# Tables and rows of a two-axis convolution made in four parts of 32 channels, three of them during the products

## The chip, the cores and the metric

The kernel runs on one core of a Trainium2 chip (eight cores, two dies). The metric is the device time of one execution in microseconds. PE is TensorE, DVE VectorE, ACT ScalarE, POOL GpSimd, SP SyncE, which issues the DMAs here.

## The reference, cut

For 2 images of 128 channels of 256x256, float32, the input is normalised in groups of four channels, convolved along both axes with kernels of 512 taps (256 forward, 256 backward) that come from 64 complex modes per channel, and added to itself.

```python
dt = jnp.exp(log_dt); dtA = dt[:, None] * A                      # A, C complex, (128, 64)
K = C * (jnp.exp(dtA) - 1.0) / A
vand = jnp.exp(dtA[:, :, None] * jnp.arange(L))                  # (128, 64, 256)
k = 2.0 * jnp.einsum('chn,hnl->chl', K, vand).real               # (2, 128, 256): forward, backward
...
y = irfftn(rfftn(gn(x)) * k1f * k2f)[..., :L1, :L2] + gn(x) * D  # k1 along rows, k2 along columns
out = x + y
```

## The kernel before, in words

**The rows.** Each channel and axis has a row of 512 taps. The powers of the modes are split as position = 32a + b, with 8 values of a and 32 of b. `tab` holds 40 tables of 128 modes x 256 (two axes of 128 channels): turns (lines 416, 553, 863), their rounding and fraction (871 to 874), sine (564), modulus by exponential (551, 557), product (885, 441, 461). The mode factors `kc` are worked out on POOL (lines 401 to 435). The eight coarse tables times the factors, plus the same with real and imaginary halves exchanged by PE (736), give `g_b` (905, 909). For each channel and axis a small float32 matmul (749) with 32 columns of weights and 16 moving columns sums over the modes; eight transposes per direction (757) put the channels on partitions, and DVE and ACT scale the rows to two float16 parts, high and low (928 to 937). They go to DRAM (`v_rows`), and come back as `W` (load_w, line 307): for a group of four channels 16 rows, each shifted by two from partition to partition, a Toeplitz matrix of 1 MB.

**The products.** The loop has 128 pairs: 32 groups x 2 images x 2 halves of two channels. A step j does the first product of pair j+1 (line 690, 24 matmuls into `z_ps`) and the second of pair j (line 706, 24 into `y_ps`). ACT makes `u_sb` and `xh` three pairs ahead (606, 612), POOL `xl` (507) and the residual `t_sb` (512); ACT and DVE turn `z_ps` into `zh` and `zl` (620, 951), DVE adds the result to `t_sb` (965) and takes bn_stats of x twelve pairs ahead (806). Every fourth step has the statistics of a group: sums on PE (669), root on ACT (577, 580), reciprocal on DVE (817), a Newton step on POOL (476 to 498).

**The order.** All of it is written out by hand; each engine runs its list in order and waits on counting semaphores. Steps -1 to 15 and the last 16 are unrolled, the rest is a loop over bodies of 16. SP's list (lines 337 to 352), per unit of one image and group: wait and load x eight units ahead, wait and store the unit before, and in every second unit wait for the second products of the last group and load the next W. `y_bc` is the factor that takes the scales back out; it goes through DRAM (lines 327 and 330). All tables, all rows and the factor are made before step 0.

Of the kernel before, what the change touches and what calls it, by code (L numbers as in the profile page):

```python
# [11 lines left out]
I32 = mybir.dt.int32  # L36
# [8 lines left out]
LOW, HIGH = 32, 8  # L45
U_SCALE = 64.0
# [16 lines left out]
BODY = 16  # L63
# [3 lines left out]
def conv_block(nc, x, D, A_re, A_im, C_re, C_im, log_dt, out):  # L67
# [3 lines left out]
    v_dram = nc.dram_tensor("v_rows", [C, 4, 2 * L], F16, kind="Internal")  # L71
    y_dram = nc.dram_tensor("y_factor", [2, C // 2], F32, kind="Internal")

    ctx = ExitStack()
    with ctx:
# [6 lines left out]
        def sem(name):  # L82
            return ctx.enter_context(nc.semaphore(name))


        x_lo = sb("x_lo", [P, 4, GC, 2 * L])
# [15 lines left out]
        d_grp = sb("d_grp", [P, 2, GC])  # L102
        u_coef = sb("u_coef", [P, 4, 2, 2])
        t_coef = sb("t_coef", [P, 4, 2, 2, GC])
        y_grp = sb("y_grp", [P, 4, GC])
# [3 lines left out]
        phase = sb("phase", [P, 1])  # L109


        gen = ExitStack()
        whole = sb("whole", [P, 2, HIGH, 2 * P], where=gen)
        mod_hi = sb("mod_hi", [P, HIGH, 2 * P], where=gen)
        srcs = sb("srcs", [P, 14, 2, N], where=gen)
        a_in = sb("a_in", [P, 2, 2, N], where=gen)
        c_in = sb("c_in", [P, 2, 2, 2, N], where=gen)
        ldt = sb("ldt", [P, 2], where=gen)
# [11 lines left out]
        kw = sb("kw", [P, 12, 2 * N], where=gen)  # L130
        kc = sb("kc", [P, 6, 2, 2 * N], where=gen)
        mod_lo = sb("mod_lo", [P, LOW, 2 * P], where=gen)
        tab = sb("tab", [P, LOW + HIGH, 2 * P], where=gen)


        g_a = whole
        g_b = mod_lo[:, 16:32, :].rearrange("p (c a) h -> p c a h", c=2)
        gb = whole[:, 0, 0:4, :].rearrange("p t h -> p (t h)").rearrange("p (h c a) -> p h c a", c=2, a=HIGH)
        H2 = C // 2
        g32 = tab[0:H2, 24:32, :].rearrange("p t h -> p (t h)").rearrange("p (r m) -> p r m", r=4)  # L140
        v16 = tab[0:H2, 32:40, :].rearrange("p t h -> p (t h)").bitcast(F16).rearrange(
            "p (r l m) -> p r l m", r=4, l=2)
        gabs = tab[0:H2, 18:20, :].rearrange("p t h -> p (t h)")
        l1 = sb("l1", [H2, 4], where=gen)
        rl1 = sb("rl1", [H2, 4], where=gen)
        yf = sb("yf", [H2, 2], where=gen)
        gen.close()


        u_sb = sb("u_sb", [P, 4, 4, 2, P])  # L150
        xh = sb("xh", [P, 4, 4, 2, P], F16)
        xl = sb("xl", [P, 4, 4, 2, P], F16)
        t_sb = sb("t_sb", [P, 4, GC, 2 * L])
        x_hi = sb("x_hi", [P, 4, GC, 2 * L])
        zh = sb("zh", [P, 2, 4, 2, P], F16)
        zl = sb("zl", [P, 2, 4, 2, P], F16)


        genp = ExitStack()
        p_turn = pb("p_turn", [P, 4, 512], where=genp)  # L160
        p_mode = pb("p_mode", [P, C // 2, 2 * HIGH], where=genp)
        p_kturn = p_mode[:, :, :].rearrange("p h m -> p (h m)")
        genp.close()
        genq = ExitStack()
        p_rows = pb("p_rows", [C // 2, 2, HIGH, P], where=genq)
        genq.close()
# [3 lines left out]
        warm_ps = pb("warm_ps", [P, 512])  # L170


        s_ldt = sem("log_dt_loaded")
        s_a = sem("a_loaded")
        s_c = sem("c_loaded")
        s_dbc = sem("d_broadcast")
        s_const = sem("constants_ready")
        s_phase = sem("phase_ready")
        s_st = sem("first_squares_cleared")
        s_v = sem("vector_chain")  # L180
        s_tau = sem("tau_ready")
        s_em = sem("em_ready")
        s_k = sem("mode_factor_chain")
        s_den = sem("denominator_ready")
        s_rden = sem("reciprocal_ready")
# [7 lines left out]
        s_mod = sem("moduli_ready")  # L193
        s_turns = sem("scalar_turns_ready")
        s_pturns = sem("pool_turns_ready")
        s_whole = sem("whole_turns_ready")
        s_frac = sem("fractions_ready")
        s_sine = sem("sines_ready")
        s_tab = [sem(f"tables_ready_axis{a}") for a in range(2)]
        s_ptab = sem("pool_tables_ready")  # L200
        s_fpool = sem("pool_fractions_ready")
        s_swap = sem("exchanged_in_psum")
        s_ga = sem("g_a_ready")
        s_g = sem("g_ready")
        s_mode = sem("mode_sums_in_psum")
        s_gb = sem("mode_sums_in_sbuf")
        s_rows = sem("rows_in_psum")
        s_g32 = sem("rows_in_sbuf")
        s_g32b = sem("backward_rows_in_sbuf")
        s_hi = sem("v_hi_ready")  # L210
        s_l1 = sem("absolute_sums_ready")
        s_l1v = sem("vector_absolute_sums_ready")
        s_rl1 = sem("scales_of_v_ready")
        s_yf = sem("y_factor_ready")
        s_v16 = sem("v_rows_ready")
        s_vout = [sem(f"v_rows_stored{e}") for e in range(2)]
        s_yout = sem("y_factor_stored")
        s_wfirst = sem("first_toeplitz_half_loaded")
        s_mean1 = sem("group1_means_in_psum")
        s_ybc = sem("y_factor_broadcast")  # L220


        x_loaded = [sem(f"x_loaded{i}") for i in range(8)]
        w_loaded = [sem(f"w_loaded{i}") for i in range(2)]
# [10 lines left out]
        dg_done = sem("d_group_done")  # L235
        coef_done = sem("coef_done")
        y_done = sem("y_group_done")
# [8 lines left out]
        y_free = sem("y_banks_free")  # L246

        block = ctx.enter_context(nc.Block())

        TURNS = PAIRS // BODY

        def exists(it, j):

            return not isinstance(it, int) or 0 <= BODY * it + j < PAIRS

        def least(value):

            return max(value, 0) if isinstance(value, int) else value

        def x_tile(v):

            return x_lo[:, v] if v < 4 else x_hi[:, v - 4]

        def run_steps(eng, step):
            for j in range(-1, BODY):  # L270
                step(0, j)
            with eng.Fori(1, TURNS - 1) as it:
                for j in range(BODY):
                    step(it, j)
            for j in range(BODY):
                step(TURNS - 1, j)

        v_view = g32[:, :, :].rearrange("p (e x) (d a b) -> p e x d a b", e=2, d=2, a=HIGH)

        def row_parts(c):  # L280

            for a in range(2):
                dst = v_view[:, :, a, c, :, :].rearrange("p e a b -> p a e b")
                if c == 0:
                    dst = dst[:, ::-1, :, ::-1]
                yield dst, p_rows[:, c, :, 64 * a:64 * a + 64].rearrange("p a (e b) -> p a e b", e=2)

        @block.sync
        def _(sp):
            with nc.allow_non_contiguous_dma(reason="two numbers per channel"):  # L290
                for a in range(2):
                    sp.dma_start(ldt[:, a:a + 1], log_dt[a].rearrange("(h o) -> h o", o=1)).then_inc(s_ldt, 16)
            for a in range(2):
                sp.dma_start(a_in[:, 0, a, :], A_re[a]).then_inc(s_a, 16)
                sp.dma_start(a_in[:, 1, a, :], A_im[a]).then_inc(s_a, 16)
# [4 lines left out]
            def load_x(v, g):  # L300
                sp.dma_start(x_tile(v), x_v[v % 2, g]).then_inc(x_loaded[v], 16)
# [10 lines left out]
            for v in range(1, 4):  # L312
                load_x(v, v // 2)
# [686 lines left out]
```

## Time and profile before

| | us |
|---|---|
| median of 3 runs | 812.06 |
| lowest, highest | 809.97, 812.57 |
| the profiled execution: span, first to last instruction | 811.9 |

The profile is of one execution, and its span is the nearest there is to that execution's own time. The page gives busy time per engine, the chain that ended last and the costliest groups of instructions; the trace behind it is asked for instructions in order of time, the chain in order of time, busy time by stretch, and DMA landings. In a row of instructions the columns are: start, busy time of the row's instructions together, engine, line, operation, out<-in, shape, count, and in brackets the idle time before and what ended it.

### The profile page before, as it was taken

The page shows a single profiled execution, that of the slowest core. Times are in us where ns is not written, and L with a number is a line of the kernel's source. Part 1 is how long each engine was busy: PE and PEld are TensorE (multiplying, and loading weights), DVE is VectorE, ACT ScalarE, POOL GpSimd, SP SyncE. Part 2 cuts the span into 40 slices and gives each one's busy share as a digit, 9 for nine tenths or more (in the row PEclk, how much of TensorE's full clock was granted, in tenths as well). Part 3 has the DMA queues.
Part 4 walks back from the last instruction along what each step waited for, and adds up shares of the span by engine and source line. Part 5 has one row for each costly group of instructions (what it writes and reads, how often), then busy time and mean ns, then how long its engine had stood idle before and what let it go on. Part 6 is the DMA issues. An engine that isn't in the chain of part 4 may idle for free.

```text
span 811.9 us, 18918 instructions
## 1 busy us (share of the span) xinstructions
PE 729.7 (90%) x6776; PEld 639.4 (79%) x6776; DVE 590.7 (73%) x970; ACT 508.4 (63%) x682; POOL 600.0 (74%) x795
## 2 busy tenths in 40 slices
PE   0046757999999999999999999999999999999997
PEld 0026636888888888888888888888888888888886
DVE  7969974777777777777777777777777777776454
ACT  3940174776667666666677677666776666766661
POOL 4999064877777777778887777877777777778780
PEclk9996577999999999999999999999999999999999
DMA  6000058877777777778887778877777877764443
GB/s 229 1 0 2 14 157 246 277 232 252 254 246 246 250 246 246 245 240 257 259 258 244 241 244 255 257 237 242 240 242 239 252 251 244 243 195 150 144 142 138
DMA packets 136245, 169.59 MB, mean 209 GB/s; under 512 B 4752, under 2 KB 70544, under 8 KB 136208
## 3 DMA queue, kind: packets, MB, share of 16 engines
q1 hardware_dynamic: 136208, 169.10, 66.2%
q8 instruction: 23, 0.38, 0.2%
q14 instruction: 14, 0.11, 0.0%
HBM read 101.45 MB, written 67.63 MB: 208 GB/s over the span
## 4 chain that ended last, share of the span: by engine, by line
PE 86%; POOL 7%; DVE 4%; DMA 2%; issue 1%; ACT 1%; SPq 0%; POOLq 0%; DVEq 0%
PE z_ps L690 42%; PE y_ps L706 41%; POOL tab L389 2%; PE p_mode L749 1%; DMA W<-v_rows 1%; POOL tab L416 1%; POOL kc L389 1%; DVE tab L885 1%; POOL whole L389 1%; POOL kw L389 1%; PE p_rows L757 0%; PE st_ps L669 0%; POOL srcs L389 0%; DVE mod_lo L909 0%; DVE tab L936 0%
## 5 line engine op out<-in xcount | busy, mean ns | idle before, releaser
L690 PE MATMUL z_ps<-W,xh 128*128 128x256 f16 x2048 | 346.0, 274 | 7.5 <-DMA W<-v_rows 7.5
L706 PE MATMUL y_ps<-W,zh 128*128 128x256 f16 x2048 | 345.5, 273 | 0.5 <-DVE t_sb L965 0.5
L507 POOL TENSOR_TENSOR xl<-u_sb,xh 128x1024 f16<-128x1024 f32 x128 | 273.4, 2136 | 42.2 <-ACT xh L612 42.0
L951 DVE SCALAR_TENSOR_TENSOR zl<-z_ps,zh 128x512 f16<-128x512 f32 x256 | 164.8, 686 | 181.5 <-ACT zh L620 181.5
L690 PE MATMUL z_ps<-W,xl 128*128 128x256 f16 x1024 | 279.3, 273 | 0.0
L706 PE MATMUL y_ps<-W,zl 128*128 128x256 f16 x1024 | 277.5, 271 | 0.0
L620 ACT ACTIVATE zh<-z_ps 128x1024 f16<-128x1024 f32 x128 | 130.9, 1023 | 163.9 <-PE z_ps L690 163.8
L690 PEld LDWEIGHTS z_ps<-W,xh 128*128 128x128 f16 x2048 | 199.4, 98 | 34.1 <-DMA W<-v_rows 7.2
L706 PEld LDWEIGHTS y_ps<-W,zh 128*128 128x128 f16 x2048 | 196.7, 96 | 28.5 <-DVE zl L951 0.8
L965 DVE SCALAR_TENSOR_TENSOR t_sb<-y_ps,y_grp,t_sb 128x512 f32<-128x512 f32 x256 | 179.3, 741 | 1.6 <-PE y_ps L706 1.6
L612 ACT ACTIVATE xh<-u_sb 128x1024 f16<-128x1024 f32 x128 | 135.3, 1057 | 4.0
L706 PEld LDWEIGHTS y_ps<-W,zl 128*128 128x128 f16 x1024 | 101.6, 99 | 12.7
L690 PEld LDWEIGHTS z_ps<-W,xl 128*128 128x128 f16 x1024 | 101.0, 99 | 12.6
L512 POOL TENSOR_SCALAR t_sb<-x_lo,t_coef 128x512 f32<-128x512 f32 x128 | 98.2, 777 | 0.0
L512 POOL TENSOR_SCALAR t_sb<-x_hi,t_coef 128x512 f32<-128x512 f32 x128 | 97.8, 775 | 0.0
L478 POOL TENSOR_TENSOR nw<-r 128x2 f32<-128x2 f32 x32 | 6.3, 196 | 112.3 <-DVE r L817 112.3
L806 DVE BATCH_NORM_STATS2 bst<-x_hi 128x6 f32<-128x512 f32 x128 | 81.4, 678 | 10.8 <-DMA x_hi<-in_x 10.8
L606 ACT ACTIVATE u_sb<-x_lo,u_coef 128x1024 f32<-128x1024 f32 x64 | 85.5, 1336 | 3.8 <-POOL u_coef L497 3.8
L606 ACT ACTIVATE u_sb<-x_hi,u_coef 128x1024 f32<-128x1024 f32 x64 | 85.4, 1335 | 0.0
L806 DVE BATCH_NORM_STATS2 bst<-x_lo 128x6 f32<-128x512 f32 x128 | 83.7, 697 | 0.0
L577 ACT ACTIVATE ve<-st_ps,eps_gn 128x2 f32<-128x2 f32 x32 | 8.4, 262 | 51.7 <-PE st_ps L669 51.7
L749 PE MATMUL p_mode<-mod_lo,tab 128*32 128x16 f32 x512 | 24.1, 252 | 12.6 <-DVE mod_lo L909 12.6
(128 smaller groups left out, 401.9 us busy)
## 6 DMA issues: line engine op xcount, KB each, us to landing
out<-t_sb SPq DMA_DIRECT2D x63, 1024.0 KB, 5.6
x_lo<-in_x SPq DMA_DIRECT2D x32, 1024.0 KB, 5.4
x_hi<-in_x SPq DMA_DIRECT2D x32, 1024.0 KB, 5.4
W<-v_rows SPq DMA_DIRECT2D x31, 1032.0 KB, 8.3
W<-v_rows SPq DMA_DIRECT2D x2, 516.0 KB, 7.7
out<-t_sb SPq DMA_DIRECT2D x2, 512.0 KB, 2.8
v_rows<-tab SPq DMA_DIRECT2D x2, 256.0 KB, 3.0
c_in<-in_L_conv_C_re SPq DMA_DIRECT2D x2, 64.0 KB, 2.1
```

The costliest lines, as they stand in the source:

```text
L389: return pool.tensor_tensor(out, a, b, op)
L507: pool.tensor_tensor(xl[:, jj % 4], u_sb[:, jj % 4], xh[:, jj % 4], ALU.subtract).then_inc(xl_done, 1)
L512: ins = pool.tensor_scalar(t_sb[:, v % 4, c, :], x_tile(v)[:, c, :], t_coef[:, k, 0, b, c:c + 1], t_coef[:, k, 1, b, c:c + 1], ALU.mult, A ...
L606: act.activation(u_sb[:, jj % 4], x_tile(v)[:, c:c + 2, :].rearrange("p c (s q t) -> p (c s) t q", s=2, t=2), ACT.Identity, bias=u_coef[:, ...
L612: act.activation(xh[:, jj % 4], u_sb[:, jj % 4], ACT.Copy).then_inc(xh_done, 1)
L620: act.activation(zh[:, z], z_ps[:, z].rearrange("p i (a r t) -> p (i a) t r", a=2, t=2) [:, :, ::-1, ::-1], ACT.Copy, scale=Z_SCALE).then_ ...
L690: ins = pe.matmul(z_ps[:, jj % 2, i, L * t:L * t + L], u[:, jj % 4, 2 * i + s, t, :], W[:, w, row + half, s:s + L], start=n_mm == 0, stop= ...
L706: ins = pe.matmul(y_ps[:, i, L * s:L * s + L], z[:, j % 2, 2 * i + t, s, :], W[:, w, row + half, t:t + L], start=n_mm == 0, stop=n_mm == 5)
L749: ins = pe.matmul(p_mode[q:q + 32, hs, :], tab[:, HIGH:, a * P + h], g_b[:, :, :, a * P + h], start=True, stop=True)
L806: dve.bn_stats(bst[:, q, u, c + i, :], x_tile(v)[:, c + i, :]).then_inc(bn_done, 1)
L951: ins = dve.scalar_tensor_tensor(zl[:, k, :, s, :], z_v[:, :, 1 - s, ::-1], Z_SCALE, zh[:, k, :, s, :], ALU.mult, ALU.subtract)
L965: dve.scalar_tensor_tensor(t_v, y_v, y_grp[:, k, c:c + 1], t_v, ALU.mult, ALU.add).then_inc(y_free, 1)
```

## The change

Only 32 channels (`CH`) are made before step 0; the other three parts are made during the products, each in a turn of 32 steps, by `tables(c, r)` on every engine, r the step within the turn. The tables have 40 x 2 x 32 columns, `ang` for angles, exponents and moduli, `osc` for turns and sines, in three pieces of 8, 16 and 16 entries. Angles and exponents are one two-input operation per piece on broadcast operands. The modulus is added in the exponent table; rounding and fraction are on DVE; for later parts exponents, products, the first factor and the sum are on POOL. The rows are transposed by DVE (`rows_out`), all scaling is on DVE (`row_scales`), and the factor is spread by one PE matmul (`y_factor`) in place of the trip through DRAM. The mode factors move from POOL to DVE. The first two units' statistics are taken on ACT, from whole units. The parameters come packed in two arrays, so two DMAs bring them in place of ten, and the eight first x tiles are loaded at once. All 128 steps are unrolled. In a step j, `tables` stands after the split of pair j+3 on POOL, between that split and `z_hi(j+1)` on ACT, between the two products on PE, and between `sums(j+12)` and `z_lo(j+1)` on DVE. `both_sums` becomes separate sums for the first three groups, and `mean_sum(1)` and `dev_sum(1)` come ahead of the first product on PE.

```diff
+CH = 32
+PIECES = ((0, HIGH), (HIGH, HIGH + LOW // 2), (HIGH + LOW // 2, ENT))
...
         def _(sp):
+            sp.dma_start(a_in[:, :], params).then_inc(s_par, 16)
...
+            def store_rows(c):
+                sp.wait_ge(g_vhi, 2 * c + 2)
+                sp.wait_ge(g_vlo, 2 * c + 2)
+                for a in range(2):
+                    sp.dma_start(v_dram.ap()[CH * c:CH * c + CH, a].rearrange("h l m -> h (l m)"),
+                                 v16[CH * a:CH * a + CH, :, :].rearrange("h l m -> h (l m)")).then_inc(g_vout, 16)
...
+            for U in range(2, 8):
+                load_x(U)
+            store_rows(0)
+            sp.wait_ge(g_vout, 32)
+            sp.dma_start(W[:, 0, 0:8, :], w_rows(0, 0, 8)).then_inc(w_first, 16)
...
+            for U in range(UNITS):
+                if U + 8 < UNITS:
+                    sp.wait_ge(u_done, 2 * U + 2)
+                    sp.wait_ge(t_done, 2 * U + 2)
+                    load_x(U + 8)
+                if U:
+                    sp.wait_ge(y_done, 4 * U)
+                    sp.dma_start(out_v[(U - 1) % 2, (U - 1) // 2], t_sb[:, (U - 1) % 4, :, :]
+                                 ).then_inc(stored[(U - 1) % 4], 16)
+                if U % (TURN // 2) == 12 and U // (TURN // 2) + 1 < NCHUNK:
+                    store_rows(U // (TURN // 2) + 1)
+                if U % 2 == 0 and U and U // 2 + 1 < G:
+                    sp.wait_ge(s2_done, 4 * U)
+                    if (U // 2 + 1) % (CH // GC) == 0:
+                        sp.wait_ge(g_vout, 32 * ((U // 2 + 1) // (CH // GC)) + 32)
+                    load_w(U // 2 + 1)
...
         def _(pool):
+            def tables(c, r):
+                if r == 9:
+                    exponents(c, 0)
+                elif r == 10:
+                    exponents(c, 1)
+                elif r == 12:
+                    exponents(c, 2)
+                elif r == 15:
+                    products(c, 0)
+                elif r == 16:
+                    products(c, 1)
+                elif r == 18:
+                    products(c, 2)
+                elif r == 19:
+                    part_a(c, 0)
+                elif r == 20:
+                    part_a(c, 1)
+                elif r == 21:
+                    part_sum(c, 0)
+                elif r == 22:
+                    part_sum(c, 1)
...
         def _(act):
+            def tables(c, r):
+                if r == 9:
+                    sines(c, 0)
+                    sines(c, 1)
+                elif r == 10:
+                    sines(c, 2)
+                elif r == 13:
+                    moduli(c, 0)
+                    moduli(c, 1)
+                elif r == 14:
+                    moduli(c, 2)
...
         def _(pe):
+            def mode_sums(c, a):
+                pe.wait_ge(g_tab, 3 * c + 3)
+                pe.wait_ge(g_sum, 2 * c + 2)
+                for h in range(CH):
+                    ins = pe.matmul(gen_ps[32 * a:32 * a + 32, 2 * HIGH * h:2 * HIGH * h + 2 * HIGH],
+                                    osc[:, HIGH:, a, h], g_a[:, :, :, a, h], start=True, stop=True)
+                ins.then_inc(g_mode, 1)
...
+            def tables(c, r):
+                if r == 18:
+                    exchange(c)
+                elif r == 23:
+                    mode_sums(c, 0)
+                elif r == 24:
+                    mode_sums(c, 1)
+                elif r == 28:
+                    y_factor(c)
...
         def _(dve):
+            def tables(c, r):
+                if r < 3:
+                    angles(c, r)
+                elif r < 6:
+                    whole_turns(c, r - 3)
+                elif r < 9:
+                    fractions(c, r - 6)
+                elif r == 19:
+                    part_b(c, 0)
+                elif r == 20:
+                    part_b(c, 1)
+                elif r == 25:
+                    rows_out(c)
+                elif r == 26:
+                    row_scales(c)
+                elif r == 29:
+                    y_scales(c)
```

## Rows read from the trace of the kernel before

**Rows 1.** The page: the span, and the chain that ended last by engine.

```profile
span 811.9 us, 18918 instructions
...
PE 86%; POOL 7%; DVE 4%; DMA 2%; issue 1%; ACT 1%; SPq 0%; POOLq 0%; DVEq 0%
```

**Rows 2.** Stretches: window, its length, busy PE, PEld, DVE, ACT, POOL, PEclk, DMA, GB/s.

```profile
87.00:99.00 12.00, 12.00 (x257) 11.96 (x257) 11.69 (x18) 0.91 (x1) 0.00 (x0) 0.50 0.01 3
230.00:430.00 200.00, 200.00 (x1826) 177.00 (x1824) 148.52 (x255) 137.29 (x178) 152.85 (x215) 1.00 0.76 244
```

**Rows 3.** The chain in order of time, 400 to 425 us: start, length, what.

```profile
400.27 2.64 PE z_ps L690 x24
402.91 2.65 PE y_ps L706 x24
405.55 0.12 PE st_ps L669 x2
```

**Rows 4.** Instructions in order of time, 0 to 130 us.

```profile
3.31 0.17 DVE L789 TENSOR_SCALAR wk<-ldt 128x2 f32<-128x2 f32 x1 [2.22 <-DMA ldt<-in_L_conv_log_dt]
...
14.33 1.51 PE L721 MATMUL p_turn<-ident,srcs 128*128 128x128 f32 x6 [14.33 <-DVE srcs L843]
...
20.83 0.28 DVE L851 SCALAR_TENSOR_TENSOR em<-wk,em 128x128 f32<-128x128 f32 x1
...
23.95 1.31 DVE L873 TENSOR_SCALAR whole<-tab 128x2048 f32<-128x2048 f32 x1
25.29 2.44 DVE L874 TENSOR_TENSOR tab<-tab,whole 128x2048 f32<-128x2048 f32 x1
...
57.77 1.98 PE L736 MATMUL p_turn<-tab,swap 128*128 128x512 f32 x4 [1.70 <-POOL tab L389]
...
59.16 1.28 ACT L630 ACT_TABLE_LOAD   x1
...
86.92 12.06 PE L749 MATMUL p_mode<-mod_lo,tab 128*32 128x16 f32 x256 [6.01 <-DVE mod_lo L909]
...
104.51 0.68 DVE L922 TENSOR_REDUCE l<-tab 64x1 f32<-64x512 f32 x1 [1.60 <-ACT tab L639]
...
106.60 1.41 DVE L936 SCALAR_TENSOR_TENSOR tab<-tab,rl 64x512 f16<-64x512 f32 x2
...
110.99 0.37 SPq L324 DMA_DIRECT2D W<-v_rows  x1
...
114.93 0.38 PE L690 MATMUL z_ps<-W,xh 128*128 128x256 f16 x2 [0.40 <-DMA W<-v_rows]
...
127.18 0.61 PE L690 MATMUL z_ps<-W,xh 128*128 128x256 f16 x2 [7.08 <-DMA W<-v_rows]
```

**Rows 5.** Two short stretches: columns as in rows 2.

```profile
65.00:67.00 2.00, 0.00 (x0) 0.00 (x0) 2.00 (x1) 0.00 (x0) 2.00 (x2) 0.72 0.00 0
130.00:131.00 1.00, 1.00 (x8) 0.73 (x7) 0.00 (x0) 0.00 (x0) 0.00 (x0) 0.63 1.08 360
```

**Rows 6.** Instructions in order of time, DVE and POOL, steps around 405 us.

```profile
404.08 1.29 DVE L951 SCALAR_TENSOR_TENSOR zl<-z_ps,zh 128x512 f16<-128x512 f32 x2 [1.12 <-ACT zh L620]
405.29 1.40 DVE L965 SCALAR_TENSOR_TENSOR t_sb<-y_ps,y_grp,t_sb 128x512 f32<-128x512 f32 x2
406.61 1.27 DVE L806 BATCH_NORM_STATS2 bst<-x_lo 128x6 f32<-128x512 f32 x2
...
410.41 2.14 POOL L507 TENSOR_TENSOR xl<-u_sb,xh 128x1024 f16<-128x1024 f32 x1
```

**Rows 7.** SP's issue of a W load in the loop, and the landings of line 308.

```profile
407.53 0.37 SPq L308 DMA_DIRECT2D W<-v_rows  x1
...
DMA to landing us min/median/max: 8.0/8.3/10.8
```

**Rows 8.** Instructions in order of time, DVE, two products of tables beside POOL.

```profile
59.18 2.91 DVE L885 TENSOR_TENSOR tab<-tab,mod_lo 128x1024 f32<-128x1024 f32 x1 [0.39 <-ACT tab L564]
...
68.67 12.26 DVE L885 TENSOR_TENSOR tab<-tab,mod_lo 128x1024 f32<-128x1024 f32 x1
```

More of the change, by code:

```diff
@@ L245, in conv_block @@
         s2_done = sem("second_product_done")
-        y_free = sem("y_banks_free")
+        y_done = sem("results_done")
         block = ctx.enter_context(nc.Block())
[L255 to L276, printed above, removed]
@@ L288, in _, with high @@
+        def high(buf):
+            return buf[:, 0:HIGH, :, :]
+        swapped = gen_ps[:, :].rearrange("p (e a h) -> p e a h", e=HIGH, a=2)
+        mode_rows = gen_ps[0:2 * CH, :].rearrange("p (h m) -> p m h", m=2 * HIGH)
         @block.sync
         def _(sp):
[L290 to L295, printed above, removed]
@@ L535, in _ @@
+            newton(0)
+            pool.wait_ge(s_kturn, 1)
+            for n in range(3):
+                split(n)
+            newton(1)
+            for j in range(PAIRS):
+                if j and j % 4 == 0 and j // 4 + 1 < G:
+                    newton(j // 4 + 1)
+                split(j + SPLIT_LEAD)
+                if j // TURN + 1 < NCHUNK:
+                    tables(j // TURN + 1, j % TURN)
         @block.scalar
         def _(act):
+            junk = u_sb[:, 0:2].rearrange("p k c t q -> p (k c t q)")
@@ new lines, in _ @@
+            deviation(1)
+            root(1)
+            z_hi(0)
+            for j in range(PAIRS):
+                if j and j % 4 == 0 and j // 4 + 1 < G:
+                    root(j // 4 + 1)
+                if j == 2:
+                    deviation(2)
+                split(j + SPLIT_LEAD)
+                if j // TURN + 1 < NCHUNK:
+                    tables(j // TURN + 1, j % TURN)
+                z_hi(j + 1)
+                if j and j % 4 == 0 and j // 4 + 2 < G:
+                    deviation(j // 4 + 2)
@@ new lines, in _ @@
+            mean_sum(1)
+            dev_sum(1)
+            first_product(0)
+            for j in range(PAIRS):
+                if j and j % 4 == 0 and j // 4 + 1 < G:
+                    if j // 4 + 2 < G:
+                        both_sums(j // 4 + 2)
+                    else:
+                        dev_sum(j // 4 + 1)
+                first_product(j + 1)
+                if j // TURN + 1 < NCHUNK:
+                    tables(j // TURN + 1, j % TURN)
+                second_product(j)
+                if j == 1:
+                    mean_sum(2)
@@ new lines, in _, with both @@
+            k2, k3, k4, k5 = (kw[:, i, :] for i in range(2, 6))
+            def both(row):
+                return row.unsqueeze(1).to_broadcast([P, 2, 2 * N])
+            dve.wait_ge(s_k, 10)
+            chain(dve.reciprocal(k2, k2))
+            dve.wait_ge(s_sin, 1)
+            dve.tensor_tensor(k3, sinh[:, :], sinh[:, :], ALU.mult)
+            dve.tensor_tensor(k5, ep[:, :], sin1[:, :], ALU.mult)
+            dve.tensor_tensor(kc[:, 4], kc[:, 4], both(k2), ALU.mult)
+            chain(dve.tensor_tensor(kc[:, 5], kc[:, 5], both(k2), ALU.mult))
@@ new lines, in _ @@
+            for n in range(4, 8):
+                sums(n)
+            y_scales(0)
+            for n in range(8, 10):
+                sums(n)
+            root_reciprocal(1)
+            for n in range(10, 12):
+                sums(n)
+            z_lo(0)
+            for j in range(PAIRS):
+                sums(j + STAT_LEAD)
+                if j and j % 4 == 0 and j // 4 + 1 < G:
+                    root_reciprocal(j // 4 + 1)
+                if j // TURN + 1 < NCHUNK:
+                    tables(j // TURN + 1, j % TURN)
+                z_lo(j + 1)
+                results(j)
```

1082 lines of the change are left out of this document (476 added, 606 removed).

## The prediction

> **What bounds the kernel now.** I read the page first, for the span and the chain that ended last: TensorE holds 86% of the chain, and POOL and VectorE share most of the rest [rows 1]. The split by stretches says where that rest lies: from 230 to 430 us PE is busy in every microsecond at the full clock, while VectorE, ScalarE and POOL are idle for a quarter of it or more; from 87 to 99 us it is busy too, but at half the clock and with the small mode sums [rows 2]. So there are two stages. In the loop PE is the bound: the chain in order of time is one product of 24 matmuls after the other, 2.64 and 2.65 us each, so 5.29 us for a step of two products [rows 3]. Before the loop the time is a chain through all engines that builds the rows. The first product starts at 114.93, the second only at 127.18 after 7.08 us of waiting for W [rows 4], and from there the stream to the end takes 811.9 - 127.2 = 684.7 us. What the change takes out ahead of that stream is gained; what it puts into PE's stream, or makes PE wait for, is lost.
>
> **The opening.** Only 32 of 128 channels are made ahead, 2560 elements of a partition instead of 10240. I follow the new chain (VectorE for most of it).
> 1. Parameters to the sources of the turns: same work, one DMA instead of two first: 14 us as now (VectorE from 3.31 to PE's transposes at 14.33 [rows 4]).
> 2. The second exponential ends at 21.1 now, with a reciprocal of about 1 us in it that is moved: 20.
> 3. Angles, fractions, exponents: two-input operations, 2.44 us for 2048 elements, and the rounding 1.31 for 2048 [rows 4]: 3 x 3.0 + 1.6 = 10.6, to 30.6. The sines and exponentials of ScalarE run beside it, with two table loads of 1.28 [rows 4].
> 4. The mode factors, on POOL until now, come to VectorE: some 17 operations, at 0.28 for 128 elements [rows 4] and up to half as much again for 256, with the reciprocal: 6, to 36.6. Eight transposes and two copies follow, about 3, to 39.7; the products of the tables (3.0) lie beside them.
> 5. Two parts, a sum, on half tables: six operations of 0.6: 43.3.
> 6. A quarter of the mode sums: 12.06 us for half of them now [rows 4], so 6.0 at half the clock: 49.3.
> 7. A block transpose of 64x512, which the trace doesn't show (below 0.35, above 1.3; I take the 0.68 of the reduction over the same shape), the reduction itself, small operations, and four scalings of half rows at about half of 0.7 each [rows 4]: 3.5, to 53.
> 8. Rows to DRAM and the first half of W back: between VectorE's last row at 108.0 and the load's issue 3.0 us passed, and 3.9 from there to the product [rows 4]: with one more DMA 7.4, to 60.4. The statistics of group 1, which PE now sums ahead of its first product, need eight bn_stats of 0.64 [rows 6] and a round through ScalarE after step 7: 61.
>
> So the first product starts at **61** (57 if the small steps overlap, 66 if they stretch). The eight x loads now queued first, 8.4 MB, are through by about 40 us at the page's rates. The small y-factor transfers go. The end without anything else: 61 + 2.65 + 684.7 = **748.4**, 63.5 less.
>
> **Added to PE in the loop**, three times: an exchange, 0.9 (1.98 for two [rows 4]); mode sums of 64 channel-axis pairs, 128 records. At half the clock they take 6.0; if they halve at the full clock 3.0; I take 4.0, since PE enters them at the full clock, as the products around them run. The sum for the y factor is like the 0.12 of the statistics [rows 3], say 0.2. Together 5.1, three times **15.3** (12 to 21). The Trainium skill, "TensorE: Matmul & The Clock Gate", section "Wait — 56ns, not 53.3ns?", says small matmuls never start less than about 25 ns apart; by it the sums would take an estimated 3.2 and this term 12.9. No row here shows small matmuls at the full clock.
>
> **Added to SP: a wait with a load behind it.** SP stores a part's rows within its turn for unit 12 of 16, and the W load of the group after next stands behind. Count from the end of the second product of step 25 (r = 25). PE wants that W (pairs 28 to 31) after two more products, at 5.3. VectorE comes to the row scales of step 26 late: the result of step 25, the bn_stats of step 26, with the transpose and reduction of step 25 ahead of both, bring it to about 2.5. Scaling takes 2 alone and up to 4 beside POOL, so rows are ready at 5.2. Two stores are issued, 1.0, then the load, at 6.3. Today the same load is issued 2 us after the step begins that leaves three steps for it (at 407.53, the step's first product at 405.67 by [rows 3]), and lands in 8.0 to 10.8, median 8.3, behind a store of 1 MB [rows 7]. Here the queue is empty: 3.9 for half a W [rows 4] gives about 6.2 for a whole one. Landing at 12.5, so PE waits **7.2** (4.3 with everything early, 11.3 with 8.3 and contention). Then the clock: after today's wait of 7.08 PE ran at half clock from 127.18 until about 130.75, in the window from 130 to 131 at a mean of 0.63 [rows 4, 5], so 1.8 us were lost. 9.0 a time, **27.0** in all.
>
> **Added to VectorE**, steps 0 to 8 of each part: nine operations, 3.0 + 1.6 + 3.0 = 7.6 us. It has (200 - 148.5)/200 x 5.29 = 1.36 us a step free [rows 2], 12.2 in nine, and results end 2.3 us before PE's next second product wants the bank (406.0, the first of the pair from 405.29 [rows 6], against 408.3 by the pieces of [rows 3]). It fits if POOL doesn't hold it up. Where it did: 2.91 for a 1024-element product that is 1.2 by the 2.44 for 2048, and once 12.26 [rows 8]. In the loop POOL's two-input subtraction runs 2.14 of each 5.29 us [rows 6]. I take 1.0 a part, **3.0** (0 to 37, below).
>
> The Trainium skill, "SBUF — State Buffer", section "Who interferes with whom", says that VectorE with two SBUF inputs and POOL lock each other out for a whole instruction. By that rule each operation waits for at most one of POOL's; the 2.91 agrees, the 12.26 doesn't.
>
> **Added to POOL**, steps 9 to 22: 15 us of two-input products by 2.14 for 1024, beside 1.25 us a step free [rows 2], 17.4 in all. It fits, but the last five steps carry 6.4, and PE's sums wait for the last: 0.8 (0 to 3), **2.4**. **ScalarE** gets four table loads (5.1) and 5 us of functions in steps 9 to 16, with 1.66 free a step by [rows 2] and the 2.9 us by which the low part (ready at 405.37) precedes its product at 408.3 [rows 3, 6]: nothing. Without that cover it would be 1 to 2 us a part. Unrolled steps and fewer small copies: nothing, since PE has no gap to fill; a straight program could cost fetches, but the steps from 130 us to the loop are unrolled already.
>
> Sum: 748.4 + 15.3 + 27.0 + 3.0 + 2.4 = **796.1**, 15.8 below the span. The span of 811.9 stands 0.2 below the median of the runs, 812.06, so I take it for the time.
>
> **Rivals.**
> - *W isn't late.* If the rows are ready two steps earlier than I count, PE waits for nothing: 796.1 - 27.0 = 769. For it: only order, no amount of work, causes the wait. Against: the rows of step 26 can't be ready before 3, and half a W took 3.9 to land [rows 4]. Chance 0.12.
> - *VectorE and POOL hold each other up, and it is slower.* Place: the nine operations of steps 0 to 8. If each waits for one subtraction of 2.14, the part needs 7.6 + 19.3 = 26.9 against 12.2 + 2.3 of cover: 12.4 us, three times 37, in the place of the 3.0: 830. It decides from a mean wait of 1.47 us, where (7.6 + 13.2 - 14.5) x 3 = 19 eats what is left of the gain. For it: the 12.26. Against: POOL has its subtraction on for only 40% of a step. Chance 0.15. This is what the rule on the lock allows at worst.
> - *The clock falls around the sums.* With PE idle from 65 to 67 us it fell (mean 0.72) [rows 5], and 12 us of sums never raised it [rows 2]. If both pieces of each part run low and cost 1.8 after each: 2.0 + 3.6, three times 16.8: 813, no change. Against: each piece lies between dense products. Chance 0.12.
> - *The opening isn't shorter.* It is a chain of latencies; at a first product from 76 it would be 811. Against: the long pieces go by size. Chance 0.05.
>
> **The numbers.** My case, 0.56, has its own range of 783 to 811, from the bounds above. About 0.3% is what a measurement of this kernel can tell from no change, so faster is below 809.6 and slower above 814.5. Faster: 0.52 of my case, 0.12, and 0.06 from the low sides of the others: 0.70. Same: 0.12, mostly the clock's case. Slower: 0.18, mostly the second rival. 772 to 826 leaves out some 0.08 below and 0.10 above.
>
> **What would show it.** Right: a first product near 61, three idle stretches of PE of 5 to 10 us ended by a W load, ahead of pairs 28, 60 and 92, each followed by a few microseconds at half clock; sums of 1.5 to 3 us twice per part; PE busy elsewhere. Wrong: no such waits (first rival), PE waiting for VectorE's results or low parts in steps 0 to 8 (second), half clock from step 23 on (third), or a first product after 70 (fourth).

## The result and the profile after

| | us |
|---|---|
| before, median of 4 runs beside the changed kernel | 812.32 (809.97 to 814.1) |
| after, median of 4 runs | 830.96 (825.83 to 832.55) |
| ratio | 1.0215, interval 1.0195 to 1.0235 |
| forecast | 796 (772 to 826), slower 0.18 |

The changed kernel is 2.1% slower. The forecast had the wrong sign, and the time lies above its range. The four runs of the changed kernel lie between 825.83 and 832.55, and the granted clock falls as the span grows (0.971 at 824.0, 0.958 at 830.8); the profile is of a run near the top, so a few microseconds between two single spans can be the clock's alone.

First the page of the changed kernel: the span, and the chain by engine, against [rows 1].

```profile
span 830.5 us, 17185 instructions
...
PE 60%; DVE 13%; POOL 13%; issue 6%; ACT 5%; DMA 2%; SPq 0%; POOLq 0%; ACTq 0%; DVEq 0%
```

PE's share of the chain falls from 86% to 60%: other engines now set the end in places. Where that is, the stretches tell (columns as in [rows 2]).

```profile
45.00:49.00 4.00, 4.00 (x68) 4.00 (x68) 0.00 (x0) 3.97 (x4) 2.77 (x2) 0.50 0.01 4
230.00:430.00 200.00, 187.65 (x1684) 162.68 (x1684) 144.46 (x243) 128.03 (x163) 153.54 (x179) 0.96 0.69 214
400.00:405.00 5.00, 5.00 (x27) 3.48 (x26) 0.75 (x1) 0.00 (x0) 0.00 (x0) 0.50 0.02 3
408.00:412.00 4.00, 4.00 (x61) 3.80 (x59) 1.29 (x2) 3.90 (x9) 3.58 (x9) 1.00 0.48 178
434.00:437.00 3.00, 3.00 (x16) 2.10 (x15) 0.00 (x0) 0.00 (x0) 0.00 (x0) 0.50 1.04 405
```

From 230 to 430 us, where PE had no idle microsecond [rows 2], it is idle for 12.4 now, and the granted clock is 0.96. The other four windows are for the clock: opening sums at the half level (1.2 GHz), products behind the first loop sums (400 to 405) at the half level, the second piece of loop sums (408 to 412) at the full one (2.4 GHz), products behind a wait for W (434 to 437) at the half level. What PE waited for, in all, how often, and the longest:

```profile
PE z_ps L622 <- DMA W<-v_rows: 18.5, 3, 6.2
...
PE y_ps L638 <- DVE t_sb L771: 10.0, 9, 2.1
...
PE gen_ps L658 <- POOL g_a L333: 3.4, 3, 1.2
```

The three waits for W were forecast. Of the nine waits of second products (y_ps) for a result to leave its bank, six were not: two belong to VectorE's steps 0 to 8, which had a price, and one stands ahead of the last product, as in the kernel before. Here is a whole part's end, in the chain in order of time:

```profile
394.45 1.24 POOL g_a L333
395.68 0.14 issue
395.82 4.34 PE gen_ps L658 x64
400.16 5.23 PE y_ps L638 x24
...
408.27 4.30 PE gen_ps L658 x64
412.57 4.29 PE y_ps L638 x24
...
424.66 0.83 DVE v L812 x2
425.49 1.16 DVE v L816 x2
...
426.72 0.33 SPq L271
427.09 0.42 SPq L271
427.56 5.98 DMA W<-v_rows
433.58 5.30 PE z_ps L622 x24
```

POOL's last sum ends, 64 records of mode sums (32 matmuls, as before two records each) take 4.34 us, and the product behind them 5.23 instead of 2.65 [rows 3]. Again sums of 4.30 and a product of 4.29. Then VectorE scales the rows, SP issues two stores and the load of W, the load takes 5.98, and the product behind it runs at half clock for 5.30. Last the instructions in order of time: the opening, and the stretch around step 10 of the second part made in the loop.

```profile
41.11 8.29 PE L658 MATMUL gen_ps<-g_a,osc 128*32 128x16 f32 x128 [0.29 <-DVE g_a L933]
...
63.09 0.38 PE L622 MATMUL z_ps<-W,xh 128*128 128x256 f16 x2
...
317.17 1.28 ACT L485 ACT_TABLE_LOAD   x1
318.46 1.76 ACT L485 ACTIVATE osc<-osc,phase_2pi 128x512 f32<-128x512 f32 x2
320.13 1.00 ACT L537 ACTIVATE zh<-z_ps 128x1024 f16<-128x1024 f32 x1
321.17 1.29 DVE L758 SCALAR_TENSOR_TENSOR zl<-z_ps,zh 128x512 f16<-128x512 f32 x2 [4.61 <-ACT zh L537]
322.37 1.40 DVE L771 SCALAR_TENSOR_TENSOR t_sb<-y_ps,y_bc,t_sb 128x512 f32<-128x512 f32 x2
323.26 0.38 PE L638 MATMUL y_ps<-W,zh 128*128 128x256 f16 x2 [1.39 <-DVE t_sb L771]
```

The first product starts at 63.09, against 61 forecast. At step 10 ScalarE loads a function table and makes two sines, and only then `zh`; VectorE stands idle for 4.61 until it can split `z_ps`. Behind that in its list is the result of the step before, which comes late too, and PE waits 1.39 for the bank that it empties.

**The accounts.** A product runs 2.65 us at full clock and nothing else stands in PE's stream; so the loss in the loop is PE's idle time, the excess of single products over 2.65, and the extra matmuls. A wait is counted here from 2.65 after the start of the product before, where the list above counts from the end of that product's last record, 0.16 later. Summed over the trace, beside the forecast:

| term | forecast | in the trace |
|---|---|---|
| first product | 61 | 63.1 |
| end without losses in the loop | 748.4 | 748.6 = 63.1 + 2.65 + 684.7 - 1.8 |
| mode sums, 6 pieces | 12.0 | 26.1 |
| exchanges and y factors | 3.3 | 4.4 (3 x 1.02 + 3 x 0.43) |
| waits for W | 21.6 | 19.0 (6.36, 6.32, 6.32) |
| half clock behind them | 5.4 | 8.5 |
| half clock behind mode sums | 0 | 8.0 (five of six pieces, 1.1 to 2.5) |
| half clock in step 10, once | 0 | 1.65 |
| ScalarE: waits in steps 10 and 14 | 0 | 9.3 (six waits, 1.30 to 2.28) |
| POOL: waits ahead of the first sums | 2.4 | 3.9 (1.31, 1.29, 1.32) |
| VectorE: steps 0 to 8 | 3.0 | 1.4 (first turn only) |
| losses in the loop | 47.7 | 82.3 |
| sum | 796.1 | 830.9, against a span of 830.5 |

The 1.8 in the second line is the half clock behind the wait for W that the kernel before had at its second product [rows 4, 5]; it was left in 684.7, and nearly made up for a first product 2.1 later than forecast.

### The profile page after: what moved, and what is told of

Its sections match the earlier page's. It is cut to its first block, busy times and chain, and to the rows that moved or that the text cites. A ratio compares the mean times of both kernels' runs of the same rounds, so it can differ in the third digit from the quotient of the medians.

```text
span 830.5 us, 17185 instructions
## 1 busy us (share of the span) xinstructions
PE 756.6 (91%) x6768; PEld 654.2 (79%) x6768; DVE 591.3 (71%) x1018; ACT 520.9 (63%) x664; POOL 593.3 (71%) x724
## 4 chain that ended last, share of the span: by engine, by line
PE 60%; DVE 13%; POOL 13%; issue 6%; ACT 5%; DMA 2%; SPq 0%; POOLq 0%; ACTq 0%; DVEq 0%
PE y_ps L638 27%; PE z_ps L622 27%; POOL xl L387 5%; PE gen_ps L658 4%; POOL t_sb L391 4%; DVE t_sb L771 3%; DVE zl L758 2%; ACT zh L537 2%; DMA W<-v_rows 2%; DVE bst L741 2%; POOL g_a L333 2%; POOL osc L333 1%; PE y_ps L645 1%; ACT u_sb L522 1%; DVE osc L787 1%
## 5 line engine op out<-in xcount | busy, mean ns | idle before, releaser
L622 PE MATMUL z_ps<-W,xh 128*128 128x256 f16 x2048 | 351.2, 276 | 18.5 <-DMA W<-v_rows 18.5
L638 PE MATMUL y_ps<-W,zh 128*128 128x256 f16 x2048 | 355.8, 278 | 10.0 <-DVE t_sb L771 10.0
L771 DVE SCALAR_TENSOR_TENSOR t_sb<-y_ps,y_bc,t_sb 128x512 f32<-128x512 f32 x256 | 180.6, 742 | 38.8 <-PE y_ps L638 38.5
L391 POOL TENSOR_SCALAR t_sb<-x_sb,t_coef 128x512 f32<-128x512 f32 x256 | 207.0, 819 | 0.0
L522 ACT ACTIVATE u_sb<-x_sb,u_coef 128x1024 f32<-128x1024 f32 x128 | 170.6, 1333 | 13.7 <-POOL u_coef L377 13.2
L741 DVE BATCH_NORM_STATS2 bst<-x_sb 128x6 f32<-128x512 f32 x248 | 157.6, 678 | 0.0
L658 PEld LDWEIGHTS gen_ps<-g_a,osc 128*32 128x32 f32 x512 | 33.8, 167 | 6.3 <-issue 6.3
L658 PE MATMUL gen_ps<-g_a,osc 128*32 128x16 f32 x512 | 34.4, 220 | 3.7 <-POOL g_a L333 3.4
L333 POOL TENSOR_TENSOR osc<-osc,ang 128x1024 f32<-128x1024 f32 (+1 forms) x9 | 18.0, 2002 | 0.0
L744 DVE BATCH_NORM_AGGREGATE st<-bst 128x2 f32<-128x24 f32 x62 | 16.4, 264 | 2.1
```

The source lines that it names most:

```text
L333: return pool.tensor_tensor(out, a, b, op)
L391: ins = pool.tensor_scalar(t_sb[:, U % 4, c, :], x_sb[:, U % 8, c, :], t_coef[:, kk, 0, b, c:c + 1], t_coef[:, kk, 1, b, c:c + 1], ALU.mul ...
L522: act.activation(u_sb[:, n % 4], x_pair(n).rearrange("p c (s q t) -> p (c s) t q", s=2, t=2), ACT.Identity, bias=u_coef[:, kk, 1, b:b + 1] ...
L622: ins = pe.matmul(z_ps[:, n % 2, i, L * t:L * t + L], u[:, n % 4, 2 * i + s, t, :], W[:, g % 2, row + half, s:s + L], start=n_mm == 0, sto ...
L638: ins = pe.matmul(y_ps[:, i, L * s:L * s + L], z[:, n % 2, 2 * i + t, s, :], W[:, w, row + half, t:t + L], start=n_mm == 0, stop=n_mm == 5)
L658: ins = pe.matmul(gen_ps[32 * a:32 * a + 32, 2 * HIGH * h:2 * HIGH * h + 2 * HIGH], osc[:, HIGH:, a, h], g_a[:, :, :, a, h], start=True, s ...
```

## The experiments

**The theory** was that three causes add up: SP's stores ahead of a load of W; mode sums in runs to the same 32 output columns, which cost twice what those by turns do and leave the clock low; and ScalarE's tables ahead of `zh`. **The rivals**: the price of the sums follows the clock, not their order; the runs pay for moving operands 4 bytes apart; the clock alone costs most of it; the unrolled program or the opening costs something that the accounts put elsewhere. Each edit stands against the changed kernel unless it says the kernel before.

**1. The rows stored behind the load of W, not ahead of it.**

```diff
-                if U % (TURN // 2) == 12 and U // (TURN // 2) + 1 < NCHUNK:
-                    store_rows(U // (TURN // 2) + 1)
                 if U % 2 == 0 and U and U // 2 + 1 < G:
...
                     load_w(U // 2 + 1)
+                if U % (TURN // 2) == 12 and U // (TURN // 2) + 1 < NCHUNK:
+                    store_rows(U // (TURN // 2) + 1)
```

> SP issues the W load of the group after next first and only then waits for the part's rows. If that order is the whole cause of the three waits for W, the waits of 6.3 us and the half clock after each (2.7 us) go: 831 - 27 = 804 (797 to 810), and pairs 28, 60 and 92 start without idle time. Rival: the W load is late for another reason, or the wait moves to the load that needs the rows (pairs 32, 64, 96): idle time of 2 us or more there, and a time of 815 or more.

Measured: 804.56 (803.77 to 805.83), ratio to before 0.9903 (0.9886 to 0.992), span 802.7, 27.8 less than the 830.5 of the changed kernel's profile. No wait for W is left in the loop. The term was 19.0 + 8.5 = 27.5: shown. The clock behind the mode sums fell at all six pieces here, 10.4 in all against 8.0; step 10's 1.65 and 1.0 of the opening went.

**2. Mode sums by turns of the two column groups.**

```diff
-            def mode_sums(c, a):
+            def mode_sums(c, half):
...
-                for h in range(CH):
-                    ins = pe.matmul(gen_ps[32 * a:32 * a + 32, 2 * HIGH * h:2 * HIGH * h + 2 * HIGH],
-                                    osc[:, HIGH:, a, h], g_a[:, :, :, a, h], start=True, stop=True)
+                for h in range(CH // 2 * half, CH // 2 * half + CH // 2):
+                    for a in range(2):
+                        ins = pe.matmul(gen_ps[32 * a:32 * a + 32, 2 * HIGH * h:2 * HIGH * h + 2 * HIGH],
+                                        osc[:, HIGH:, a, h], g_a[:, :, :, a, h], start=True, stop=True)
```

> The mode sums of a part go to the two axes' output partitions by turns instead of 32 to one axis and then 32 to the other; the same matmuls in another order. If sums in a run to the same 32 output columns can't overlap their weight loads, a piece of 64 records takes 3.0 us or less instead of 4.35, and the falls of the clock after them become rarer: 8 us of sums and 0 to 8 of the clock less, 815 to 823. Rival: the price comes from the steps of 256 bytes in the tables or from the full work of the pass: pieces stay at 4.3, time 828 to 833.

Measured: 807.40 (807.26 to 809.52), ratio 0.9943 (0.9924 to 0.9962), span 805.7. That is more than was expected of it. The costliest groups of PE by line, first of the changed kernel, then of this one (busy time, mean of one, idle time before):

```profile
L658 PE MATMUL gen_ps<-g_a,osc 128*32 128x16 f32 x512 | 34.4, 220 | 3.7 <-POOL g_a L333 3.4 <-DVE g_a L933 0.3
```

```profile
L659 PE MATMUL gen_ps<-g_a,osc 128*32 128x16 f32 x512 | 18.0, 217 | 4.7 <-POOL g_a L333 3.4 <-DVE g_a L934 1.3
```

The same 512 records take 18.0 in place of 34.4, 35 ns a record against 67, while one takes as long as before (220 and 217 ns): by turns more of them overlap. The starts of single records show how. In a run one starts 64 to 68 ns after the other (piece from 408.20, changed kernel, behind its first); by turns they start in pairs, one to each group, 6 to 10 ns apart, and the next pair starts 64 to 66 ns after the pair before (piece from 393.28, this kernel, behind its first pair). So each group takes one record in some 65 ns, and two groups go side by side. Of the 24.8 between the spans, 12.5 are the loop's pieces (2.27 each), 4.5 an earlier first product (58.6), some 6.5 half clock that no longer occurs (only two of six pieces are followed by it, and step 10 is not), and 1.4 less half clock behind the waits for W. The expectation had 8 for the pieces and nothing for the opening.

**3. ScalarE makes `zh` first, then its tables.**

```diff
                 split(j + SPLIT_LEAD)
+                z_hi(j + 1)
                 if j // TURN + 1 < NCHUNK:
                     tables(j // TURN + 1, j % TURN)
-                z_hi(j + 1)
```

> ScalarE does its table work of a step after the high part of z instead of before it. If the waits of PE in steps 10 and 14 (4.0, 2.9 and 2.9 us in the three parts) come from the high part standing behind sines, exponentials and table loads, they go: 9 us less, 822 (818 to 825). Rival: the work then delays u and its high part of the next step, and PE waits for the first product's input instead: no change, 828 to 833.

Measured: 823.92 (823.14 to 825.17), ratio 1.0136 (1.0119 to 1.0153), span 823.4. What PE waited for:

```profile
PE y_ps L638 <- DVE t_sb L771: 1.6, 3, 0.9
```

Nine waits of 10.0 became three of 1.6; in steps 10 and 14 nothing is left but 0.2 twice a step later. So the order on ScalarE was the cause of 9 us. The time falls by 7.0, since a part is lost again: all six pieces of sums are followed by half clock here, 11.2 in all against 8.0.

**4. The kernel before, with its mode sums in runs.** Its sums go to two column groups by turns (`e = n % 2`); here to one for 32 matmuls, then to the other.

```diff
-                    hs, e = n // 2, n % 2
+                    hs, e = 32 * (n // 64) + n % 32, n // 32 % 2
```

> The kernel before, with its mode sums in runs of 32 to the same output columns, where they alternated between two. If alternation is what made them 47 ns a record, they go to about 65: each half of the sums takes 16.6 instead of 12.06 us, and since only the second half lies on the chain, the time grows by about 4.5 us, to 817. Rival: 47 ns stay and the time stays at 812.

Measured: 814.96 (814.08 to 815.59), ratio 1.0031 (1.002 to 1.0042). In order of time, PE:

```profile
68.82 32.02 PE L749 MATMUL p_mode<-mod_lo,tab 128*32 128x16 f32 x512 [4.98 <-DVE mod_lo L909]
```

62.5 ns a record at half clock, against 12.06 / 256 = 47 by turns [rows 4]. The order alone raises the price in the old kernel too. The sums are 8 us longer in all, but they fill the 6.01 of waiting that stood between their halves [rows 4]: they end at 100.84 instead of 98.98, and the first product starts at 116.98 instead of 114.93. That is why the time moves by only 2.4, less than expected.

**5. The changed kernel with neighbours far apart in a run.** The order within a run is 0, 16, 1, 17 and so on, so consecutive matmuls read and write 16 channels apart.

```diff
-                for h in range(CH):
+                for n in range(CH):
+                    h = CH // 2 * (n % 2) + n // 2
```

> The sums stay in runs of 32 to one axis and the same 32 output columns, but follow each other in the order 0, 16, 1, 17 and so on, so that the tables read by neighbours lie 64 bytes apart instead of 4. If the price of a run comes from the shared output columns, pieces of 64 records stay at 4.3 us and the time at about 831. Rival: it comes from neighbours' addresses; then the pieces fall towards the 2.3 us of the sums by turns, and the time to about 810.

Measured: 827.12 in a single run, beside 811.93 for the kernel before. By line:

```profile
L659 PE MATMUL gen_ps<-g_a,osc 128*32 128x16 f32 x512 | 34.3, 219 | 4.6 <-POOL g_a L333 3.4 <-DVE g_a L934 1.1
```

34.3 against 34.4: a distance of 4 bytes is not the cause. The span, 825.3, lies within those of the changed kernel's own runs (824.0 to 830.8). What the slow cases share and the fast ones don't is one column group for consecutive matmuls.

**6. Runs cut in two, with a product between.** Experiment 1, and each run of 4.35 as two of 2.2 (the second behind the second product).

```diff
-            def mode_sums(c, a):
+            def mode_sums(c, a, half):
...
-                for h in range(CH):
+                for h in range(CH // 2 * half, CH // 2 * half + CH // 2):
...
+            def tables_after(c, r):
+                if r == 23:
+                    mode_sums(c, 0, 1)
+                elif r == 24:
+                    mode_sums(c, 1, 1)
```

> The W load first, as in the first of these kernels (804.6), and the sums still in runs to one axis, but each piece of 4.35 us cut into two of 2.2 with a product between them: the same work. If the clock falls because one stretch of sums is long, the 10.4 us lost after them go: 794 (791 to 798). Rival: the clock answers to the weak work in all, or to the wait ahead of it, and 802 to 807 stays.

Measured: 798.15 (797.52 to 803.96), ratio 0.9812 (0.9796 to 0.9829), just above the range that was expected; the profiled execution has a span of 800.7, 2.0 below experiment 1's. In order of time, PE:

```profile
197.17 2.23 PE L658 MATMUL gen_ps<-g_a,osc 128*32 128x16 f32 x32 [1.06 <-POOL g_a L333]
...
203.74 2.26 PE L658 MATMUL gen_ps<-g_a,osc 128*32 128x16 f32 x32
```

Each piece still costs 70 ns a record, so the price of the sums stays. But half clock follows only the piece that PE had waited for: 1.66, 1.15, 1.66 behind the first of each part, nothing behind the other nine, 4.5 in place of the 10.4 of experiment 1. So the fall comes of long thin work (small matmuls, such as these sums), or of a wait and thin work together, not of thin work as such. Of the 5.9 gained, this execution loses most again: 1.65 to half clock behind a wait of 2.2 in a step 10, 0.7 to that wait, which is longer than in experiment 1, and some 1.2 to the larger number of pieces.

**7. Only the first part is made.** The other three parts are left out, and all groups use the first part's rows and factors, so the output is not the convolution of those groups.

```diff
-                if j // TURN + 1 < NCHUNK:
+                if False:
                     tables(j // TURN + 1, j % TURN)
...
-                sp.dma_start(W[:, g % 2, :, :], w_rows(g, 0, GC * 4)).then_inc(w_loaded[g % 2], 16)
+                sp.dma_start(W[:, g % 2, :, :], w_rows(g % (CH // GC), 0, GC * 4)).then_inc(w_loaded[g % 2], 16)
```

> Parts two to four are not made: the products of all 32 groups use the rows and factors of the first part, so the output is another. What is left is the opening and the stream of products. If the losses all lie in the making of the later parts, the span is about 749, the forecast's 748.4, and the time 751 (746 to 756). Rival: the unrolled steps or the new order of the stream cost something of their own: 760 or more.

Measured: 750.05 (749.89 to 750.35), ratio 0.9224 (0.9208 to 0.9239). The page, and the stretch that [rows 2] show of before:

```profile
span 748.0 us, 16207 instructions
```

```profile
230.00:430.00 200.00, 200.00 (x1826) 176.89 (x1825) 148.48 (x255) 136.46 (x178) 150.01 (x195) 1.00 0.79 245
```

PE is busy throughout again, with its very count of before (1826). So the short opening gives all that was forecast of it, the unrolled steps cost nothing, and the 82.5 us between the two spans lie in the making of the other three parts.

**8. The three edits of 1 to 3 together.**

> The three edits together: the W load before the wait for the rows, the mode sums by turns between the two axes, ScalarE's table work after the high part of z. If the three losses are separate, their gains add: 26.4 + 23.6 + 7.0 from 831.0, so 774 (770 to 780). Rival: they cover each other in part (the wait for W gave the other engines time to catch up), and 785 or more is left.

Measured: 771.91 (771.82 to 772.15), ratio 0.9492 (0.9476 to 0.9508), 59.0 below the changed kernel; the three alone gave 26.4 + 23.6 + 7.0 = 57.0. They add up. Left are, above all, three waits for POOL (1.39, 1.40, 1.46) and one fall of the clock, 1.66, behind one of them.

**9. The same, with the sums in quarters.** 32 records between every two products from the end of step 23 to step 25, the rows a step later, and their stores in SP's unit 13, which has no load of W.

```diff
+                if q % 2:
+                    ins.then_inc(g_mode, 1)
...
+            def tables_after(c, r):
+                if r == 23:
+                    mode_sums(c, 0)
+                elif r == 24:
+                    mode_sums(c, 2)
...
-                elif r == 25:
+                elif r == 26:
                     rows_out(c)
-                elif r == 26:
+                elif r == 27:
                     row_scales(c)
```

> As all three, and the sums in four pieces of a quarter, between every two products from the end of step 23 on, rows one step later, rows stored one unit later. If PE's 1.3 us wait for POOL's last sum and the falls of the clock after the long pieces are what is left, both go: 766 (762 to 771). Rival: the rows come too late for the load that needs them, and PE waits for W ahead of pairs 32, 64 and 96: 775 or more.

Measured: 766.91 (766.53 to 768.01), ratio 0.9433 (0.9416 to 0.9451): faster than both kernels. Its page and the stretch:

```profile
span 765.0 us, 17193 instructions
...
PE 91%; DVE 7%; issue 1%; ACT 1%; DMA 0%; DVEq 0%
```

```profile
230.00:430.00 200.00, 199.98 (x1898) 175.69 (x1896) 162.57 (x270) 142.38 (x182) 170.33 (x201) 1.00 0.77 242
```

PE is busy for 199.98 of 200 us at the full clock. There is no wait for POOL ahead of the sums any more (they begin a product later) and no fall of the clock in the loop. The making of three parts now costs the loop little beyond its own matmuls, 12 pieces of 1.23 and 4.4 of the rest, 19.1 us.

## Why the prediction was wrong

**The opening and the stream: right.** 748.4 was forecast, experiment 7 has a span of 748.0 with the three parts left out. That the sum is nearer than its terms is luck. In the changed kernel the mode sums of the opening took 8.29 and not 6.0 (the error told below), but they began at 41.11 and not at 43.3; in experiment 7 the first product came at 62.4 and not at 61, and the 1.8 of half clock that 684.7 held too much made up for it. Unrolled steps cost nothing, as priced. Fourth rival (an opening that isn't shorter): out.

**The waits for W: right, in place, order and size.** Counted from the end of the second product of step 25 (422.2 in the loop's second part; 427.4 is where PE began to wait), the forecast had rows ready at 5.2, the load issued at 6.3 and landed at 12.5; the chain has 4.5, 5.4 and 11.4, and the load itself 5.98 against 6.2. The wait was 6.3 instead of 7.2. Behind it the clock cost 2.8 a time, not 1.8: the low stretch lasts 5.3 us and more here, against 3.6 behind the 7.08 that I took it from [rows 4]. Why it is longer behind a shorter wait stays open. Experiment 1 takes all of it away by order alone; first rival (W not late): out.

**The mode sums: the step that failed most.** I took 4.0 a part, between 6.0 at half clock and 3.0 at the full one; a part takes 8.7, outside both bounds. The row behind the bounds, 12.06 for 256 [rows 4], was of sums to two column groups by turns. The change writes them axis by axis: 32 matmuls in a row to the same 32 output columns. I scaled a duration by the clock and the count, and didn't compare the order of the loop in the diff (`for h` under a fixed `a`) with the order of the row that I took it from. In a run one record costs 67 ns at full clock (4.30 / 64), 65 in the opening, mostly at the half (8.29 / 128), and 62.5 at the half throughout (experiment 4): here the clock did not matter to it. By turns it is 35 at the full clock (experiment 2) and 47 at the half [rows 4]. The Trainium skill, "TensorE: Matmul & The Clock Gate", section "Part 3: Packing small matmuls — row/col tiling", says that matmuls whose outputs lie in different blocks of 32 partitions run side by side in the array; 18.0 against 34.4 agrees, and so do the starts, 6 to 10 ns apart, of records to different groups. The sentence of that page that I cited, on a floor of about 25 ns, does not hold for such pairs, and was of no use as a price: the nearest measured is 35 a record, and it holds only by turns. Why one group takes a record only every 65 ns was not tried.

**The clock around the sums: a rival that I gave 0.12 and 0 in the sum.** Its price, 3.6 a part for two pieces, is near the 2.7 that came (8.0 in three). I argued that each piece lies between dense products; but the pieces were twice as long as I thought, and before the first of them PE stands for 1.3 us waiting for POOL. Shorter pieces without a wait before them leave the clock up (experiments 6 and 9). So this term hung on the length of the sums and on POOL's wait, and I had set it down as independent.

**ScalarE: costed at nothing, and the cover was gone.** The 2.9 us that I named as cover was the lead of the low part over its product. A table load of 1.28, two sines of 1.76 and 1.0 for `zh` behind them use it up, because `tables` stands ahead of `z_hi` in ScalarE's list. What is late next is not `zl` itself but the result behind it on VectorE, which holds PE's bank. I had the price without cover, 1 to 2 us a part; it was 2.9 to 3.6, two waits in each of three parts. Experiment 3 removes them.

**VectorE and POOL: right that they fit, too low in size.** POOL's last sum was late by 1.3 a part, forecast 0.8. The second rival (VectorE and POOL lock each other in steps 0 to 8, 830 us) gave nearly the measured time, but its price did not occur: PE waits 1.4 in the first turn and not at all in those steps of the others. VectorE by line, 240 to 300 us:

```profile
L782 DVE TENSOR_SCALAR osc<-ang,phase 128x1024 f32<-128x1024 f32 (+1 forms) x3 | 3.5, 1183 | 0.0
L777 DVE TENSOR_TENSOR ang<-turned,steps 128x1024 f32<-128x1024 f32 (+1 forms) x3 | 3.4, 1124 | 0.0
```

In this turn the angles (L777) took 3.4 against 3.0 and the rounding (L782) 3.5 against 1.6. All nine operations took 14.0, 10.9 and 10.9 in the three turns, against 7.6: 0.48 us more an operation on average, where the second rival needed 1.47 to decide. But what it described does act. In order of time, the same operation beside POOL's subtraction in the first turn, and without it in the second:

```profile
80.57 2.13 POOL L387 TENSOR_TENSOR xl<-u_sb,xh 128x1024 f16<-128x1024 f32 x1 [2.59 <-ACT xh L529]
80.97 2.81 DVE L777 TENSOR_TENSOR ang<-turned,steps 128x1024 f32<-128x1024 f32 x1
...
273.90 1.20 DVE L777 TENSOR_TENSOR ang<-turned,steps 128x1024 f32<-128x1024 f32 x1
```

VectorE's operation begins inside the subtraction and ends 1.08 after it, about its own time alone. The Trainium skill's rule on the lock ("SBUF — State Buffer", "Who interferes with whom") agrees with these rows. Only 8 of the 27 operations begin inside a subtraction; two of them, 2.63 and 2.81 in steps 0 and 2 of the first turn, stand just ahead of the 1.4 that PE waits. A time that fits a rival is no evidence for it; the place of the waits is.

**The range.** My own case ended at 811, since I let each unknown vary by its own bounds, and the 826 came of the rivals' chances. Three terms ran over at once (sums 14.1, clock 12.8, ScalarE 9.3), and the second hung on the first in part.

## What to carry to other kernels

Before a duration from one row is used for another loop, compare the order of that loop and not only its shapes and counts: which operands change from one instruction to the next decides how far they overlap. When work is inserted in a list, put it behind the instruction for which the other engines wait in that step; twice here (SP's stores, ScalarE's tables) the same instructions, one place later, cost next to nothing. And put short pieces of thin work between dense ones, begun when their inputs are long there, for a wait and thin work together mostly brought the clock down here for what followed.

## What the runs showed of the hardware

- Matmuls of 32 weight columns and 16 moving columns, float32: 67 to 70 ns a record to one group of output columns in a row, 35 to 38 to two groups by turns, both in the loop; at half clock 62.5 (experiment 4) and 47. Each group took a record in some 65 ns at full clock, and records to two groups started 3 to 10 ns apart in the pieces right behind a product (experiments 2 and 9).
- Half clock behind thin work: 4.34 us of runs behind a wait of 1.3 us brought 1.0 to 2.5 us of loss in the products behind them, each time (changed kernel, experiments 1, 3 and 5); the second pieces, as long but with a product and no wait before them, 1.1 to 1.6 in nine of twelve. Pieces of 2.2 to 2.3 behind a wait brought 1.2 to 1.7 in six of nine, without a wait ahead, none, in experiments 2, 6 and 8; pieces of 1.23, none (experiment 9).
- A wait between dense products brought the clock down in some runs: the 2.28 in step 10 of the first turn cost 1.65 behind it in the changed kernel, and nothing in experiments 1, 2 and 5 (2.27, 2.28, 2.28). Why stays open.
- A VectorE operation with two inputs that began inside POOL's two-input subtraction took 2.81 for 1024 elements, against 1.20 without it.
- One gain in the clock was lost again elsewhere: where experiments 1 and 3 removed waits, the clock fell behind all six pieces instead of five, and longer (10.4 and 11.2 against 8.0). Why the same pieces cost the clock differently from kernel to kernel stays open.
